# Last pair's division on ScalarE, another order of work at the edges of a feed-forward loop, and that loop written out

## The diff under test

- In the last pair's softmax (called with `tile == 2`), VectorE computes only the reciprocals (`row_factor`); the eight multiplications of the rows run on ScalarE (`last_divide`).
- The key scores of tile 1 and their copy move from the seventh pair of the last group to the eighth.
- In step 0 the preparation of tile 2 (residual add, statistics, norm, transposition, key scores) and the first half of tile 1's dense product stand earlier in the lists of all four engines.
- In every step ScalarE issues `indices` ahead of `pair_exps`.
- `drain` has another order on TensorE and on ScalarE.
- Steps 1 to 8 are written out as Python steps instead of a loop with registers. Out-projection then reads `oT` directly at a constant address, and the DMA that copied each tile's part of `oT` to `oTs` is gone.

```diff
@@ -170,3 +170,2 @@
         nrT = tmp("nrT", [NKEY + EX, RH, P], fp16)
-        oTs = tmp("oTs", [P, PAIRS, P])
         gsil = tmp("gsil", [P, RH, EX, NKEY])
...
@@ -222,5 +221,4 @@
             step(0, 0, True, True, True, False)
-            with engine.Fori(0, TILES // 2 - 2) as tt:
-                for k in range(1, 3):
-                    step(tt * 2 + k, k % 2, True, True, True, True)
+            for t in range(1, TILES - 3):
+                step(t, t % 2, True, True, True, True)
             step(TILES - 3, 1, True, True, True, True)
@@ -275,12 +273,4 @@
 
-            def attended(t):
-                sp.dma_start(oTs[:], oT[:, :, bass.ds(t * P, P)]).then_inc(f_in, 16)
-
             sp.wait_ge(a_oT, GROUPS * PAIRS + 1)
             load(up_sb[:], upE, ld_up)
-            sp.wait_ge(f_yo, 3)
-            attended(3)
-            with sp.Fori(0, TILES - 5) as t:
-                sp.wait_ge(f_yo, t + 4)
-                attended(t + 4)
             with sp.Fori(0, TILES) as t:
@@ -506,2 +496,5 @@
                 prob_slot[0] = 1 - slot
+                first = isinstance(t, int) and t == 0
+                if first:
+                    ffn_norm(2)
                 if b and c:
@@ -511,3 +504,3 @@
                     probabilities(t + 1, 1)
-                if a:
+                if a and not first:
                     ffn_norm(t + 2)
@@ -645,5 +638,8 @@
 
-            def divide(n, b, s):
+            def row_factor(n, b):
                 dve.wait_ge(a_pr, 8 * n + 4 * b + 4)
                 nc.vector.reciprocal(rrec[:, b, :], rowsum[:, b, :]).then_inc(a_rec, 1)
+
+            def divide(n, b, s):
+                row_factor(n, b)
                 dve.wait_ge(a_rec, 2 * n + b + 1)
@@ -742,9 +738,9 @@
                 if tile == 2:
+                    row_factor(k + 1, 0)
                     key_tops(0, 0)
                     candidates(0)
+                    row_factor(k + 1, 1)
                     probs_copy(k, 1)
                     key_indices(0, 0)
-                    divide(k + 1, 0, 1 - s)
                     best_pairs(0)
-                    divide(k + 1, 1, 1 - s)
                     without_best(0)
@@ -899,4 +895,9 @@
                         gates(t, k)
+                first = isinstance(t, int) and t == 0
                 if b:
                     key_tops(t + 1, other)
+                if first:
+                    ffn_hid(2)
+                    ffn_stats(2)
+                    ffn_mean(2)
                 if c:
@@ -957,2 +958,10 @@
 
+            def last_divide(n, b, s):
+                ac.wait_ge(a_rec, 2 * n + b + 1)
+                for hh in range(2):
+                    for q, (lo, cnt) in enumerate(((0, KA), (KA, KEYS))):
+                        x = S[s][:, b, hh, lo:lo + cnt]
+                        nc.scalar.activation(x, x, ACT.Copy,
+                                             scale=rrec[:, b, 2 * hh + q:2 * hh + q + 1]).then_inc(a_nm, 1)
+
             def qk_copies(n, s, home=0):
@@ -1031,3 +1040,5 @@
                 if tile == 2:
+                    last_divide(k + 1, 0, 1 - s)
                     fT_copy(1, 1, 1)
+                    last_divide(k + 1, 1, 1 - s)
                 if c2:
@@ -1043,2 +1054,3 @@
                     indices(0)
+                if tile == 3:
                     sim_copy(1, 1, 1)
@@ -1154,8 +1166,6 @@
             def drain(t, slot):
-                silu(t, 0)
-                silu(t, 1)
-                w_copies(t - 1)
-                silu(t, 2)
-                silu(t, 3)
+                for h in range(RH):
+                    silu(t, h)
                 last_silu(t, slot)
+                w_copies(t - 1)
                 for k in range(2):
@@ -1175,11 +1186,16 @@
                     last_silu(t, slot)
+                if first:
+                    ffn_norm(2)
                 if b and c:
                     key_exps(t + 1, other)
-                    pair_exps(t + 1, other)
+                    if first:
+                        fT_copy(2, slot)
                     indices(t + 1)
+                    pair_exps(t + 1, other)
                 if d:
                     w_copies(t - 1)
-                if a:
+                if a and not first:
                     ffn_norm(t + 2)
                     fT_copy(t + 2, slot)
+                if a:
                     sim_copy(t + 2, slot)
@@ -1323,10 +1339,6 @@
 
-                fixed = isinstance(t, int)
-                if fixed and t == 0:
+                if t == 0:
                     pe.wait_ge(ld_out, 16)
-                if not fixed:
-                    pe.wait_ge(f_in, 16 * (t - 2))
                 for c in range(PAIRS):
-                    lhs = oT[:, c, t * P:(t + 1) * P] if fixed else oTs[:, c, :]
-                    last = mm(bank[home][:, 0:DIM], lhs, Wout_sb[:, c, :], start=(c == 0), stop=(c == PAIRS - 1))
+                    last = mm(bank[home][:, 0:DIM], oT[:, c, t * P:(t + 1) * P], Wout_sb[:, c, :], start=(c == 0), stop=(c == PAIRS - 1))
                 last.then_inc(f_yo, 1)
@@ -1406,3 +1418,3 @@
                 values(k, 1, s)
-                if tile == 2:
+                if tile == 3:
                     key_scores(1, 1, 1)
@@ -1504,15 +1516,14 @@
                 pe.wait_ge(f_act, 2 * t + 2)
-                down(slot, range(FC // 2))
-                pe.wait_ge(f_sum, 3 * t)
-                weights_T(t - 1)
-                down(slot, range(FC // 2, FC // 2 + 2))
+                down(slot, range(FC // 2 + 2))
                 pe.wait_ge(f_gate, 2 * t + 2)
                 count_less_rank(t, 1, 2)
+                pe.wait_ge(f_sum, 3 * t)
+                weights_T(t - 1)
                 pe.wait_ge(f_wh, 4 * t + 1)
                 count_less_rank(t, 2)
-                pe.wait_ge(f_wT, 2 * t)
-                up(t - 1, range(2), 6)
                 pe.wait_ge(f_wh, 4 * t + 2)
                 count_less_rank(t, 3, 2)
-                up(t - 1, range(2, 5), 6)
+                down(slot, range(FC // 2 + 2, FC))
+                pe.wait_ge(f_wT, 2 * t)
+                up(t - 1, range(3), 6)
                 pe.wait_ge(f_wh, 4 * t + 3)
@@ -1523,4 +1534,3 @@
                 last_weights_T(t, 3, False, True)
-                up(t - 1, range(5, EC), 6)
-                down(slot, range(FC // 2 + 2, FC))
+                up(t - 1, range(3, EC), 6)
                 pe.wait_ge(f_wT, 2 * t + 1)
@@ -1561,2 +1571,5 @@
                     down(other, range(FC))
+                first = isinstance(t, int) and t == 0
+                if first:
+                    f_T(2)
                 if c:
@@ -1564,2 +1577,5 @@
                     count_less_rank(t, 2)
+                if first:
+                    key_scores(2, slot)
+                    dense_up(1, other, 0)
                 if ahead:
@@ -1574,6 +1590,7 @@
                     count_less_rank(t, 3)
-                if a:
+                if a and not first:
                     key_scores(t + 2, slot)
                 if b:
-                    dense_up(t + 1, other, 0)
+                    if not first:
+                        dense_up(t + 1, other, 0)
                     if a:
```

More of the change, by code:

```diff
@@ L204, in build_program @@
                       "f_sim", "f_up", "f_act", "f_dotp"))
-        f_sel, f_arg, f_exp, f_px, f_gate, f_sil, f_wh, f_sum, f_last, f_wsil, f_trw, f_wT, f_y, f_res, f_in, f_yo, \
+        f_sel, f_arg, f_exp, f_px, f_gate, f_sil, f_wh, f_sum, f_last, f_wsil, f_trw, f_wT, f_y, f_res, f_yo, \
             f_hid, f_nr, f_trn, f_nrT, f_dif, f_tix, f_cnt, f_ohx, f_rz, f_dl, f_over, f_mean = \
             map(sem, ("f_sel", "f_arg", "f_exp", "f_px", "f_gate", "f_sil", "f_wh", "f_sum", "f_last", "f_wsil",
-                      "f_trw", "f_wT", "f_y", "f_res", "f_in", "f_yo", "f_hid", "f_nr", "f_trn", "f_nrT", "f_dif",
+                      "f_trw", "f_wT", "f_y", "f_res", "f_yo", "f_hid", "f_nr", "f_trn", "f_nrT", "f_dif",
                       "f_tix", "f_cnt", "f_ohx", "f_rz", "f_dl", "f_over", "f_mean"))
@@ L1154, in drain @@
             def drain(t, slot):
-                silu(t, 0)
-                silu(t, 1)
+                for h in range(RH):
+                    silu(t, h)
+                last_silu(t, slot)
                 w_copies(t - 1)
-                silu(t, 2)
-                silu(t, 3)
-                last_silu(t, slot)
                 for k in range(2):
@@ L1175, in step @@
                     last_silu(t, slot)
+                if first:
+                    ffn_norm(2)
                 if b and c:
                     key_exps(t + 1, other)
+                    if first:
+                        fT_copy(2, slot)
+                    indices(t + 1)
                     pair_exps(t + 1, other)
-                    indices(t + 1)
                 if d:
                     w_copies(t - 1)
-                if a:
+                if a and not first:
                     ffn_norm(t + 2)
                     fT_copy(t + 2, slot)
+                if a:
```

(13 more changed lines are left out.)

## The computation

```python
h = concat(tokenizer(x), txt)                     # 8 x 192 tokens of 256
h = h + attention(layernorm(h))                   # 16 heads, l2-normed q and k, alibi, causal
# feed-forward on a = layernorm(h):
sx, ix = top_k(sim[0], 8); sy, iy = top_k(sim[1], 8)          # 4 heads, 64 keys each side
scores, pk = top_k(sx[..., :, None] + sy[..., None, :], 8)    # 8 of 64 pairs
w = silu(dot(a, down_embed[chosen]) * softmax(scores))
out = h + sum(w * up_embed[chosen]) + silu(a @ W_up.T) @ W_down.T
```

## The kernel as it stood

| | |
|---|---|
| median of three runs | 602.89 us |
| the profiled execution | 600.45 us, span 598.7 us |
| busy: PE, DVE, ACT, POOL | 95%, 88%, 76%, 74% |
| instructions | 13,626 |
| mean granted TensorE clock | 0.986 |
| chain that ended last, by engine | PE 86%, DVE 6%, POOL 4%, ACT 2%, issue 1% |

### One profiled run, no edit

The page is one execution under the profiler, slowest core; times in us unless marked ns, Lnnn a source line. Parts: engine busy times, 40 slices in busy tenths (PEclk is TensorE's granted clock), DMA queues, the critical chain, the costliest instruction groups (busy, mean ns, idle before and its releaser), DMA issues.

```text
span 598.7 us, 13626 instructions
## 1 busy us (share of the span) xinstructions
PE 567.9 (95%) x4273; PEld 472.4 (79%) x4273; DVE 525.2 (88%) x1733; ACT 457.5 (76%) x1376; POOL 443.5 (74%) x510
## 2 busy tenths in 40 slices
PE   5897999999999999999998599999999999999978
PEld 4786999999999999999866277777777777777766
DVE  6887898888888888988789889999999999999983
ACT  4688999999999999999683675875966866866933
POOL 7668776777776677766525669789789788798781
PEclk9999999999999999999997789999999999999999
DMA  8930000000000000000002110110110111000000
GB/s 267 369 157 0 3 2 3 2 2 2 3 2 2 2 3 2 2 2 2 1 3 71 35 36 1 36 36 0 35 35 0 35 33 63 0 9 11 0 10 18
DMA packets 14459, 19.33 MB, mean 32 GB/s; under 512 B 1458, under 2 KB 12226, under 8 KB 13636
## 3 DMA queue, kind: packets, MB, share of 16 engines
q1 hardware_dynamic: 14404, 18.64, 9.2%
HBM read 12.87 MB, written 1.57 MB: 24 GB/s over the span
## 4 chain that ended last, share of the span: by engine, by line
PE 86%; DVE 6%; POOL 4%; ACT 2%; issue 1%; DMA 0%; DVEq 0%; POOLq 0%; ACTq 0%
PE psum L1259 14%; PE psum L1461 7%; PE psum L1269 7%; PE psum L1487 6%; PE psum L1331 6%; PE psum L1481 6%; PE psum L1303 6%; PE psum L1280 6%; PE psum L1350 6%; PE psum L1290 5%; PE psum L1344 4%; PE psum L1315 3%; PE psum L1468 3%; PE psum L1475 2%; PE psum L1215 2%; POOL wh L488 1%
## 5 line engine op out<-in xcount | busy, mean ns | idle before, releaser
L474 POOL TENSOR_TENSOR pxy<-epx 128x1024 f32<-128x1024 f32 x48 | 90.5, 1907 | 0.3 <-ACT epx L994 0.3
L488 POOL TENSOR_TENSOR wh<-wh 128x1024 f32<-128x1024 f32 x34 | 80.4, 2364 | 4.7 <-DVE wh L856 3.8
L375 POOL TENSOR_TENSOR pbias<-dist,slope 96x292 f32<-96x292 f32 x64 | 75.9, 1187 | 7.7 <-DVE rowmin L635 3.0
L360 POOL TENSOR_TENSOR rn<-rn,half 128x12 f32<-128x12 f32 x32 | 73.5, 2297 | 2.7
L856 DVE SCALAR_TENSOR_TENSOR wh<-psum,gsil 128x1024 f32<-128x1024 f32 x48 | 58.2, 1217 | 11.4 <-ACT gsil L1138 7.1
L1259 PE MATMUL psum<-Wq_sb,xnT_all 128*128 128x128 f32 x384 | 61.6, 283 | 1.4 <-ACT xnT_all L1072 1.1
L1259 PE MATMUL psum<-Wkv_sb,aT_all 128*128 128x128 f32 x384 | 58.6, 275 | 0.0
L954 ACT ACTIVATE up_sb<-up_sb,rowmin 96x98 f32<-96x98 f32 (+1 forms) x128 | 51.7, 407 | 5.2 <-DVE rowmin L635 5.2
L954 ACT ACTIVATE S<-S,rowmin 96x98 f32<-96x98 f32 (+1 forms) x128 | 51.7, 407 | 5.0 <-DVE rowmin L635 5.0
L1259 PEld LDWEIGHTS psum<-Wq_sb,xnT_all 128*128 128x128 f32 x384 | 50.4, 191 | 5.2 <-issue 1.8
L841 DVE TENSOR_TENSOR pxy<-psum,pxy 128x2048 f32<-128x2048 f32 x24 | 53.8, 2282 | 0.0
(11 more groups left out here) (164 smaller groups left out, 1556.1 us busy)
## 6 DMA issues: line engine op xcount, KB each, us to landing
oTs<-oT SPq DMA_DIRECT2D x8, 512.0 KB, 3.5
Wkv_sb<-Wkv SPq DMA_DIRECT2D x2, 1024.0 KB, 10.2
oT<-patches SPq DMA_DIRECT2D x4, 384.0 KB, 5.1
out<-hid SPq DMA_DIRECT2D x12, 128.0 KB, 1.7
Wq_sb<-Wq SPq DMA_DIRECT2D x1, 1024.0 KB, 7.4
Wout_sb<-Wout SPq DMA_DIRECT2D x1, 1024.0 KB, 12.1
Wup_sb<-WupT SPq DMA_DIRECT2D x1, 1024.0 KB, 14.2
down_sb<-downT SPq DMA_DIRECT2D x1, 1024.0 KB, 16.3
```

Source lines behind the costliest of these rows:

```text
L360: nc.gpsimd.tensor_tensor(rn[:], rn[:], half[:, 0:4 * TPG], ALU.pow).then_inc(a_rn, 1)
L375: nc.gpsimd.tensor_tensor(pbias[:, hh, :], dist[:], slope[:, bass.ds(m * 2 + hh, 1)].broadcast_to([QB, SC]), ALU.mult).then_inc(a_bias, 1)
L474: nc.gpsimd.tensor_tensor(pxy[:, h], e[:, h * EX:(h + 1) * EX].unsqueeze(2).broadcast_to([P, EX, NKEY]), e[:, RH * EX + h * NKEY:RH * EX + ...
L488: nc.gpsimd.tensor_tensor(wh[:, into, :], wh[:, into, :], wh[:, other, :], ALU.add).then_inc(f_sum, 1)
```

## A guess before measuring

TensorE was taken to bound the loop, so time could come only from the two edges, where VectorE and its partners hold TensorE up. 3 + 4 + 1.2 = 8.2 us off 602.9 gave 594.7 us, range 590.5 to 599.5 us.

## On the chip

Faster: a run takes 0.69% less time than it did.

The changed kernel takes 598.93 us (median of 12 runs, 595.78 to 600.89) against 603.09 us: ratio 0.9931, 95% interval 0.9913 to 0.9949. That is 4.2 us faster, where 8.2 us were forecast: the direction held, and so did the range, but the gain is only about half of the forecast one.

The account below looks back on a forecast made before the run.

Parts of the forecast that it names:

- The term for the multiplications: End of attention: moving the last pair's eight multiplications from VectorE to ScalarE wins 3 of their 5.16 us.
- The term for step 0: Step 0: work issued earlier fills TensorE's idle 2.48 and 3.45 us, winning 4 of 5.93 us.
- Drain: In drain, two products and one rank product fill TensorE's 1.96 us wait for GpSimd, winning 1.2 us.
- The loop written out: Steps 1 to 8: writing out the loop leaves its matmuls as they are and wins nothing.
- The rival of the forecast: Eight straight-code steps lose 1.5 us each to instruction fetching, 12 us against 8.2 won: 606.7 us; chance of slower 0.04.

## Afterwards

### Why the prediction had the direction right and the size wrong

**What made the kernel faster.** The main cause of the 4.2 us is the last pair's eight multiplications on ScalarE. With only them put back on VectorE, the kernel took 601.90 us against 598.93, and in the trace the way from the last pair's first row minimum to the last residual add grew by 1.85 us. With step 0 in its old order they are worth 2.6 us: that way took 292.76 us in the kernel before with its loop written out, drain accounts for 0.90 us of it, and 289.29 us were left with all of the change but step 0's order. The 2.6 us hold the later key scores of tile 1 too, which no run put back. Drain's new order gives 0.9 us, in every trace that has it (19.32 to 18.42 us from TensorE's last transposition of ranks, `nr`, to the last add). Step 0's new order gives 0.45 us beside the move of the multiplications, and 1.2 us without it; by the medians it gives 0.8 us, as the kernel with only this order put back took 599.71 us. Together it is 3.9 us, from 292.76 to 288.84. Two traces of the same lists differ by up to 0.7 us here, so that 0.45 us is inside what one trace can show, and so is the difference between 0.45 and 1.2.

**The term for the multiplications: 3 us, measured 1.9 to 2.6 by the traces and 3.0 by the medians.** The account was right but for one wait. Of 5.16 us taken from VectorE a part came back, as said, as a wait for ScalarE's indices (1.78 us) and as a slower operation beside GpSimd (0.95 us where 0.68 is usual). A wait for TensorE of 1.23 us was added that had not been foreseen: TensorE's expert dots (the products with `down_sb`) ran at a lower granted clock, 5.32 us instead of 3.62. VectorE came to tile 0's gates 1.5 us sooner in this trace, and 2.1 us sooner in those where the clock did not fall there.

**The term for step 0: 4 us, measured 0.45 to 1.2. This is the step that failed.** It took TensorE's idle time in step 0, 2.48 + 3.45 us, as time to be won by issuing other work into it, and left out how soon VectorE could follow. What could be won was less. In the old order TensorE ended step 0, since its key scores and dense product stood ahead of its transposition of tile 1's ranks, and it came to these ranks 3.20 us after VectorE was through with them (3.66 us in the kernel before). The new order took 3.06 us of this away. Then VectorE ended the stage, with GpSimd and ScalarE feeding it: in the changed kernel, one more VectorE instruction of 2.27 us in step 0 made the way to the end 2 us longer, while TensorE still stood idle for 2.38 us ahead of tile 1's ranks.

Most of the 3.06 us was lost again. VectorE was 1.44 us later at tile 1's gates, and 1.20 us were lost in step 1, which took 23.88 instead of 22.68 us on TensorE: it now waited there for what VectorE and ScalarE had to deliver, 0.73 us of it for the expert weights, which ScalarE copied at the end of unbroken work since its first gating pass (348.10 to 359.90 us). So 0.42 us were left up to tile 2's ranks.

Nor was the idle time filled. Between the rank transpositions of tile 0 and tile 1 TensorE waited 2.48 + 3.31 + 0.62 = 6.41 us with only step 0's order put back, and 2.35 + 1.36 + 2.38 = 6.09 us in the changed kernel, which has 0.73 us more behind them in step 1. What became shorter is the work itself, 17.91 us against 16.60, at a mean granted clock of 0.79 against 0.92. The clock stood at 1.2 GHz for about 10 us of step 0 in the three traces with the old order, and for 3 to 7 us in the five with the new one. How much of step 0's gain is owed to that was not tested.

**Why VectorE came later.** The norm's work had stood between GpSimd's long product and its next multiplication. With it moved ahead, VectorE's second comparison for tile 1 (`ohx`) and its distances (`dif`) fell beside GpSimd's operations, and took 2.38 and 2.28 us instead of 0.68 and 1.21, while the comparison ahead of them (`chosen`) fell from 1.75 to 0.87. With GpSimd's two products cut to a sixteenth, the comparisons took 0.41 and 0.69 us, and the way to the end was 1.3 to 1.4 us shorter. In the changed kernel VectorE waited for no result of GpSimd between the gates of tile 0 and those of tile 1, so it is the collision, and not a result that came late, that costs this time. But it cost 1.33 us in the old order too (2.43 against 1.10 us for the two comparisons), so that the new order added 0.82 us by it. The other 1.07 us, on the distances, stayed with the products cut; that they come from GpSimd's next multiplication is read from the overlap and was not tested.

The Trainium skill, "SBUF — State Buffer", "Who interferes with whom", states that a VectorE instruction with two inputs in SBUF and a GpSimd instruction that reads SBUF exclude each other, whichever is issued second waiting for the other to end. The traces agree: the comparison of 0.68 us ended 0.5 us after GpSimd's product at 336.41 us, while the mask (`wh`), with one input in PSUM, took 1.21 us in both orders. The other way round, GpSimd's multiplication took 2.11 us instead of 1.27 where it began 0.24 us behind VectorE's distances of tile 0.

**Drain: 1.2 us, measured 0.9.** Two products and a rank product filled the wait for GpSimd, as said; 0.18 us came back as a wait for VectorE and 0.36 us as one for ScalarE's copy.

**The loop written out: nothing, measured nothing.** Alone it gave a ratio of 1.0009 (0.9990 to 1.0027), and the steps took 22.68 us with registers and without. The rival of the forecast, 1.5 us a step for straight code, did not happen. ScalarE's earlier indices gave nothing either: with them put back the kernel took 598.92 us.

**The sum.** 3 + 4 + 1.2 = 8.2 us was forecast. In the order multiplications, step 0, drain it is 2.6 + 0.45 + 0.9 = 3.9 us by the traces and 4.2 us by the runs. Of the 4.3 us missed by the traces, 3.55 are the term for step 0.

What stays open: the later key scores of tile 1 were put back in no run, the loss on VectorE's distances and the share of TensorE's clock were not tested, and the medians of the kernels with one part undone have intervals of about 1.3 us to either side, so that the smaller parts rest on one trace each.

### What to carry to other kernels

Idle time of the busiest engine inside a transition isn't a gain by itself. Follow what ended it: if it ended on another engine's result, filling the gap wins at most the work that stood behind that engine's last result, here 3.2 to 3.7 us where 5.93 us were idle, and from there on the stage is as long as the other engine's list. Then look one stage further, where the engines that feed the busiest one may not be ready either; here that cost 1.2 us. When a list is reordered, look at what then runs beside what: here moving a norm of about one microsecond on GpSimd lengthened three VectorE operations from 3.64 to 5.53 us in all.

### What the runs showed of the hardware

- VectorE operations with two SBUF inputs, and its multiplications by a column, were about two to five times as long beside a GpSimd operation: 0.68 to 2.38 us, 1.21 to 2.28 us, and 0.91 to 4.25 us for four multiplications (each four has two of 98 and two of 194 columns). Its reduction of 128x2048 to 128x256, with one input, took 2.28 us on average in every trace. On ScalarE four multiplications took 1.34 us, with no GpSimd product beside them.
- TensorE's granted clock fell to 0.5 of full speed, which is 1.2 GHz, for 3 to 10 us after waits in the last pair or in step 0, and the place differed between executions of the same lists: the same expert dots took 3.62 or 5.32 us. Where VectorE had to wait for them this moved the gates of tile 0 by 0.6 us.
- Eight steps written out instead of four turns of a loop changed the step by less than 0.02 us.
